# Attention and FFN layer on eight cores: the weights' low bits read by ScalarE and VectorE in place of GpSimd

### What does this kernel compute?

```python
# x: (2, 2048, 256), 16 heads of 16 features
q, k, v = heads(x @ Wq), heads(x @ Wk), heads(x @ Wv)
qc, kc = q - mean(q), k - mean(k)                      # over the 16 features
scores = qc @ kc.T / 16 + var(q)[:, None] * var(k)[None, :] / 16
x1 = layernorm(x + (softmax(scores) @ v) @ Wo)
h = silu(x1 @ w1.T * w1_s) * (x1 @ w2.T * w2_s)        # 1024 features
h = gelu(h @ h1.T * h1_s); h = gelu(h @ h2.T * h2_s)   # weights are ternary times 8
out = layernorm(x1 + h @ w3.T * w3_s)
```

### What does the change do?

GpSimd no longer looks at the chunks, it only moves them. The first 12 chunks are read by ScalarE in halves (512 elements, a copy to a scratch tile that keeps the sum of the row), one half behind the fourth exponential of the second to fifth quad of the pairs 2 to 7: 24 looks. The other 10 chunks are read by VectorE with one `reduce_max` each, behind the last row maximum: 4 ahead of the first division of gathered sums, 3 between the two divisions, 3 behind. The flag is then a maximum, not a sum of all chunks. `WARM_START` goes from 28 products to 18. The copy of a pair's sums goes behind the fourth exponential of the next pair's first quad.

```diff
--- before.py
+++ after.py
@@ -197,11 +197,15 @@
 K_ITEMS = [[ITEM_AT[("F", 2 + KC * tile + c)] for c in range(KC)] + [ITEM_AT[("var", tile)]] for tile in range(2)]
 SQ = 4
 STAGE = 4
-WARM_START, WARM_NORM = 28, (12, 4, 3, 1, 5)
+WARM_START, WARM_NORM = 18, (12, 4, 3, 1, 5)
 FRING = 4
 RAW = 4
 CHECK = 1024
 W_STAGE = 2
+LOOKS = 12
+LOOK_QUADS = [g for g in range(QUADS) if g // 8 >= PAIRS - LOOKS // 2 and g % 8 in (1, 2, 3, 4)]
+LOOK_AT = {4 * g + 3: k for k, g in enumerate(LOOK_QUADS)}
+assert len(LOOK_AT) == 2 * LOOKS
 
 
 def build_layer(nc, t):
@@ -288,7 +292,9 @@
         headsT = sb("headsT", [P, EC, BANK], F32)
         res = sb("res", [P, QT, E], F32)
         x1T_at = place_at[0]
-        low_sum, low_here = [at(name, [P, CHECK], F32, x1T_at + i * CHECK * 4) for i, name in enumerate(("low_sum", "low_here"))]
+        low_junk = at("low_junk", [P, CHECK // 2], BF16, x1T_at)
+        low_sum = at("low_sum", [P, 2 * LOOKS], F32, x1T_at + CHECK)
+        low_max = at("low_max", [P, 1 + len(chunks) - LOOKS], I32, x1T_at + CHECK + 4 * 64)
         x1T = sb("x1T", [P, 2, EC, BANK], F32R)
         qneg = [[at(f"qneg{p}{side}", [P, NQ], BF16, spare_at + (2 * p + side) * NQ * 2) for side in range(2)] for p in range(2)]
         above = [at(f"above{i}", [P, BANK], F32, spare_at + 4 * NQ * 2 + i * BANK * 4) for i in range(D_RING)]
@@ -354,7 +360,7 @@
             sem("res_made"), sem("mean_made"), sem("squared"), sem("std_made"), sem("rstd_made"))
         x1_made, x1T_in_psum, x1T_hi, x1T_lo = sem("x1_made"), sem("x1T_in_psum"), sem("x1T_hi"), sem("x1T_lo")
         w_staged, w_landed = [sem(f"w_staged{i}") for i in range(W_STAGE)], [sem(f"w_landed{i}") for i in range(W_STAGE)]
-        looked_at, worst_made, worst_landed, flag_set = sem("looked_at"), sem("worst_made"), sem("worst_landed"), sem("flag_set")
+        looked_at, checked, worst_made, worst_landed, flag_set = sem("looked_at"), sem("checked"), sem("worst_made"), sem("worst_landed"), sem("flag_set")
         up_made, gate_made, raw_made = sem("up_made"), sem("gate_made"), sem("raw_made")
         hi1_made, lo1_made = sem("hi1_made"), sem("lo1_made")
         layer_made = [sem(f"layer{i}_made") for i in range(2)]
@@ -461,10 +467,10 @@
                 sp.dma_start(t["out"][j], yout[:, j, :]).then_inc(out_stored, DMA)
             sp.wait_ge(out_stored, QT * DMA)
 
-        def low_half(m):
+        def low_half(m, part=slice(0, CHECK)):
 
             n, lo = chunks[m]
-            return weights[n][:, :, :].rearrange("p c o -> p (c o)")[:, lo:lo + CHECK].bitcast(U16)[:, ::2]
+            return weights[n][:, :, :].rearrange("p c o -> p (c o)")[:, lo:lo + CHECK][:, part].bitcast(U16)[:, ::2]
 
         def chunk_landed(eng, m):
             eng.wait_ge(w_landed[m % W_STAGE], (m // W_STAGE + 1) * DMA)
@@ -478,19 +484,6 @@
                     pool.wait_ge(unit_free, UNITS)
                 pool.dma_start(weights[n][:, :, :].rearrange("p c o -> p (c o)")[:, lo:lo + CHECK].bitcast(F32),
                                w_stage[i][:, :]).then_inc(w_landed[i], DMA)
-
-            def look_at(m):
-
-                chunk_landed(pool, m)
-                if m == 0:
-                    pool.wait_ge(neg_made, 4)
-                    pool.wait_ge(lo_made, len(ITEMS))
-                    nc.gpsimd.tensor_copy(low_sum[:, :], low_half(m)).then_inc(looked_at, 1)
-                    return
-                pool.wait_ge(looked_at, 2 * m - 1)
-                nc.gpsimd.tensor_copy(low_here[:, :], low_half(m)).then_inc(looked_at, 1)
-                pool.wait_ge(looked_at, 2 * m)
-                nc.gpsimd.tensor_tensor(low_sum[:, :], low_sum[:, :], low_here[:, :], ALU.add).then_inc(looked_at, 1)
 
             for i in range(SLOTS):
                 for side in range(2):
@@ -533,11 +526,7 @@
                 pool.dma_start(w_stage[i][:, :], t["w"][n].rearrange("p c o -> p (c o)")[:, lo:lo + CHECK]).then_inc(w_staged[i], DMA)
                 if m:
                     move(m - 1)
-                if m > 1:
-                    look_at(m - 2)
             move(len(chunks) - 1)
-            look_at(len(chunks) - 2)
-            look_at(len(chunks) - 1)
 
         def row_bank(i):
             return ps_row[:, i % RRING * BANK:(i % RRING + 1) * BANK]
@@ -650,10 +639,19 @@
                     nc.scalar.activation(probs[g % 2][:, e, :], col_bank[COL_BANK[4 * g + e]][:, :], ACT.Exp).then_inc(exp_done, 1)
                     if e == 3 and g in MAX_AFTER:
                         copy_max(MAX_AFTER[g])
-                    if e == 2:
+                    if e == 3:
                         for n, (_, _, last) in enumerate(SUMS):
                             if last == g - 1:
                                 copy_sum(n)
+                    if 4 * g + e in LOOK_AT:
+                        k = LOOK_AT[4 * g + e]
+                        if k:
+                            act.wait_ge(looked_at, k)
+                        else:
+                            act.wait_ge(lo_made, len(ITEMS))
+                        chunk_landed(act, k // 2)
+                        nc.scalar.activation(low_junk[:, :], low_half(k // 2, slice(k % 2 * CHECK // 2, (k % 2 + 1) * CHECK // 2)), ACT.Copy,
+                                             accum_out=low_sum[:, k:k + 1]).then_inc(looked_at, 1)
             copy_sum(len(SUMS) - 1)
 
             act.wait_ge(eps_set, 2)
@@ -813,10 +811,24 @@
             sums = group_sum[:, 0:2, :]
             nc.vector.tensor_copy(pick[:, 0, :].rearrange("p (g d) -> p g d", g=2), sums[:, :, 0:D]).then_inc(picked, 1)
             nc.vector.tensor_copy(pick[:, 1, :].rearrange("p (g d) -> p g d", g=2), sums[:, :, D:VD].to_broadcast([P, 2, D])).then_inc(picked, 1)
-            for _, (c, pairs) in sorted(GATHERS.items()):
-                normalise_gathered(c, pairs)
-            dve.wait_ge(looked_at, 2 * len(chunks) - 1)
-            nc.vector.reduce_max(worst_low[:, :], low_sum[:, :], AX_X).then_inc(worst_made, 1)
+            def look(k):
+
+                chunk_landed(dve, k)
+                nc.vector.reduce_max(low_max[:, 1 + k - LOOKS:2 + k - LOOKS], low_half(k), AX_X).then_inc(checked, 1)
+
+            (c0, pairs0), (c1, pairs1) = [GATHERS[g] for g in sorted(GATHERS)]
+            for k in range(LOOKS, LOOKS + 4):
+                look(k)
+            normalise_gathered(c0, pairs0)
+            for k in range(LOOKS + 4, LOOKS + 7):
+                look(k)
+            normalise_gathered(c1, pairs1)
+            for k in range(LOOKS + 7, len(chunks)):
+                look(k)
+            dve.wait_ge(looked_at, 2 * LOOKS)
+            nc.vector.reduce_max(low_max[:, 0:1], low_sum[:, :], AX_X).then_inc(checked, 1)
+            dve.wait_ge(checked, 1 + len(chunks) - LOOKS)
+            nc.vector.reduce_max(worst_low[:, :], low_max[:, :], AX_X).then_inc(worst_made, 1)
             dve.wait_ge(turned, 1)
             nc.vector.reciprocal(rden[:, :, :], turned_view[:, :, :, D]).then_inc(den_made, 1)
             dve.wait_ge(den_made, len(GATHERS) + 1)
@@ -1167,7 +1179,7 @@
 
 
             pe.wait_ge(flag_set, 1)
-            some = pe.value_load(flag[0:1, 0:1], min_val=0, max_val=LOW_HALF * len(chunks))
+            some = pe.value_load(flag[0:1, 0:1], min_val=0, max_val=LOW_HALF * CHECK)
 
             def ffn(whole):
```

### What does the profiler show before the change?

One profiled execution on the slowest core, in us unless ns is written; L12 is line 12 of the kernel. 1 busy time (PEld: TensorE's weight loads), 2 busy tenths in 40 slices (PEclk: granted clock), 3 DMA queues, 4 the chain that ended last, 5 costly groups with the idle time before them and its releaser, 6 DMA issues.

```text
span 360.3 us, 5282 instructions; the slowest of 8 cores (353.8 to 360.3 us)
## 1 busy us (share of the span) xinstructions
PE 335.8 (93%) x1953; PEld 160.0 (44%) x1953; DVE 228.1 (63%) x411; ACT 225.4 (63%) x425; POOL 125.3 (35%) x130
## 2 busy tenths in 40 slices
PE   7999999898998999989979989999959999999994
PEld 5344543232232222222323323322448888888884
DVE  5866247689789888898988979845144731121225
ACT  1776366666767777776868868898644642423343
POOL 9749012638646757386477250000000000000000
PEclk9888778687788888888989989999998999999998
DMA  7665775875774865766756700000000000000001
GB/s 183 230 213 117 232 228 180 197 249 162 219 211 117 232 191 172 208 178 214 230 125 199 203 9 0 2 0 2 0 5 2 0 0 2 0 1 2 0 0 58
DMA packets 17969, 41.18 MB, mean 114 GB/s; under 512 B 2966, under 2 KB 9198, under 8 KB 17942
## 3 DMA queue, kind: packets, MB, share of 16 engines
q0 software_dynamic: 7040, 23.80, 22.4%
q1 hardware_dynamic: 10902, 17.01, 16.5%
HBM read 24.32 MB, written 4.95 MB: 81 GB/s over the span
## 4 chain that ended last, share of the span: by engine, by line
PE 73%; DVE 9%; ACT 8%; DMA 4%; issue 2%; SPq 2%; ACTq 0%; DVEq 0%
PE ps_row L1182 20%; PE ps_sum L1056 15%; PE ps_col L1033 9%; PE ps_row L1002 6%; PE ps_col L902 6%; PE ps_col L928 4%; DVE part_max L759 4%; ACT probs L650 4%; DMA Q<-q_rows 3%; PE ps_row L1033 2%; DVE max_part L774 2%; DMA x_in<-in_x_keys 2%; PE ps_col L1182 2%; ACT Q L600 1%; PE ps_col L1044 1%
## 5 line engine op out<-in xcount | busy, mean ns | idle before, releaser
L759 DVE TENSOR_REDUCE part_max<-ps_row 128x1 f32<-128x512 f32 x216 | 135.2, 684 | 20.7 <-PE ps_row L1002 20.2
L650 ACT ACTIVATE probs<-ps_col 128x512 f32<-128x512 f32 x192 | 101.3, 597 | 37.2 <-PE ps_col L1033 34.6
L1002 PE MATMUL ps_row<-K,Q 54*128 54x512 bf16 x216 | 75.7, 425 | 8.6 <-DVE part_max L759 6.1
L1033 PE MATMUL ps_col<-Q,K 54*128 54x512 bf16 x324 | 81.6, 428 | 0.1
L1056 PE MATMUL ps_sum<-probs,V 128*17 128x512 f32 x512 | 75.4, 664 | 0.6 <-ACT probs L650 0.6
L1182 PE MATMUL ps_row<-hid,weights 128*128 128x512 f32 x256 | 59.7, 395 | 0.0
L1033 PEld LDWEIGHTS ps_col<-Q,K 54*128 54x128 bf16 x324 | 26.5, 96 | 70.6 <-ACT probs L650 46.2
L1182 PEld LDWEIGHTS ps_row<-hid,weights 128*128 128x128 f32 x256 | 48.2, 188 | 11.3
L493 POOL TENSOR_TENSOR low_sum<-low_sum,low_here 128x1024 f32<-128x1024 f32 x21 | 49.4, 2351 | 1.8
L1033 PE MATMUL ps_row<-Q,K 54*128 54x512 bf16 x108 | 45.9, 425 | 2.1 <-ACT probs L650 2.1
L861 DVE TENSOR_TENSOR hid<-raw,hid 128x512 fp32r<-128x512 f32 x24 | 16.5, 689 | 48.3 <-ACT hid L705 48.2
(11 more groups left out here) (123 smaller groups left out, 349.0 us busy)
## 6 DMA issues: line engine op xcount, KB each, us to landing
weights<-w_stage POOLq DMA_DIRECT2D x22, 512.0 KB, 6.0
w_stage<-in_ffn_h POOLq DMA_DIRECT2D x16, 512.0 KB, 4.8
K<-k_rows SPq DMA_DIRECT2D x16, 216.0 KB
k_rows<-stage SPq DMA_DIRECT2D x8, 384.0 KB, 6.4
w_stage<-in_ffn_w POOLq DMA_DIRECT2D x6, 512.0 KB, 5.6
K<-k_rows SPq DMA_DIRECT2D x16, 144.0 KB
x_in<-in_x_keys SPq DMA_DIRECT2D x4, 512.0 KB, 8.2
K<-k_rows SPq DMA_DIRECT2D x16, 72.0 KB
```

Of the source, the lines that this page charges most:

```text
L650: nc.scalar.activation(probs[g % 2][:, e, :], col_bank[COL_BANK[4 * g + e]][:, :], ACT.Exp).then_inc(exp_done, 1)
L759: nc.vector.reduce_max(part_max[:, p, side, tile, c:c + 1], row_bank(RING_AT[("row", n)]), AX_X).then_inc(row_free, 1)
L1002: nc.tensor.matmul(row_bank(RING_AT[("row", n)]), Q[p % SLOTS][side][rows, tile * P:(tile + 1) * P], K[p % SLOTS][side][rows, c * BANK:(c ...
L1033: nc.tensor.matmul(col_bank[COL_BANK[k]][:, :], K[p % SLOTS][side][rows, tt * P:(tt + 1) * P], Q[p % SLOTS][side][rows, :], start=(half == ...
```

### What were the times without the change?

| what | value |
|---|---|
| median of 3 runs | 361.18 us |
| the profiled execution | 362.11 us, span of its slowest core 360.3 us |
| busy shares of the span | TensorE 93%, VectorE 63%, ScalarE 63%, GpSimd 35% |
| chain that ended last | TensorE 73%, VectorE 9%, ScalarE 8%, DMA 4% |
| granted TensorE clock, 80 to 100 us / 140 to 160 us / 220 to 230 us | 0.76 / 0.81 / 1.00 |
| GpSimd additions (128x1024), 21 of them | 2338 to 2374 ns each, from 65.3 to 210.3 us |
| GpSimd conversions (128x1024), 21 of them | 1032 to 1050 ns each |
| row maxima on VectorE, 216 of them | 679 to 694 ns each, from 66.1 to 231.3 us |
| GpSimd waiting for a chunk to land in place, 60 to 240 us | 49.8 us in 19 waits |
| first x tile: feature products begin | 7.44 us |

### What was expected?

It took VectorE's 216 row maxima to set the pace from 66 to 232 us, TensorE close behind. 361.2 + 0.7 + 0.1 - 2.1 + 0.5 = 360.4 us; it predicted 360.3 us, range 355.5 to 364.5 us.

### Faster or slower?

The kernel now needs 6.1% less time.

The changed kernel takes 345.17 us, median of 4 runs (337.76 to 355.96), against 361.89 us (358.91 to 366.54) for the kernel before on the same chip. The ratio is 0.939, 95% interval 0.926 to 0.952; it leaves out the slow runs of either kernel, and so compares 337.76 and 339.71 us with 358.91 to 362.61 us. On another chip, later, it was 340.5 us against 358.05 us. The profiled execution took 339.71 us, with a span of 337.9 us on its slowest core. In the runs of 337 to 342 us all cores keep the full clock, while in the run of 350.63 us cores 6 and 7 had a mean granted clock of 0.90 and spans of 348.4 and 348.8 us, and the others 0.97 to 0.99 and 332.8 to 339.6 us. In the run of 355.96 us it was cores 0 to 3, at 0.89 to 0.90.

A forecast was written before the change was run, and what follows sets the result against it.

The forecast's parts named there:

- Fewer warming products; a lower clock afterwards may cost 0.5 us: At the start: 18 products end about 2 us sooner, TensorE idles some 2.6 us, inputs come no sooner; +0.5 us.
- VectorE's row maxima set the pace: From 66 to 232 us: 216 maxima of 0.684 us fill about 148 of 166 us, TensorE close behind.
- GpSimd's looks are on no path: In the stretch of the maxima: removing GpSimd's looks gains nothing; maxima took 679 to 694 ns with or without them.
- The weights arrive no sooner: GpSimd's chunk moves: each is waited for by GpSimd anyway, so the weights should come no sooner; nothing expected.
- The looks on ScalarE, +0.7 us: Between ScalarE's quads: 24 looks of 0.6 to 0.7 us, mostly hidden in 1.05 us gaps; 24 times 0.03 us.
- VectorE's looks in the tail, +0.1 us: Ten looks of 1.2 us: four in a gap of 4.76 us, three in 4.12, three in idle time; +0.1 us.
- The copy of the sums, -2.1 us: On ScalarE ahead of a fourth exponential, seven times: exponential up to 0.96 us sooner, a third counted, 7 times 0.3.

### Why was the prediction wrong?

The prediction was 360.3 us (its sum gives 360.4), no change; the kernel got 16.7 us faster. The main cause is TensorE's clock. In the profiled execution of the kernel before, all eight cores ran the attention stage at a granted clock of 0.81 from about 12 us to beyond 160 us; in that of the changed kernel none did. Starting with 18 warming products in place of 28 doesn't keep the clock up every time, it makes the fall rare: some pair of cores fell in 19 of 20 executions with 28 products, and in 7 of 25 with 18. That edit alone, in the kernel before, gave 350.23 in place of 359.05 us (ratio 0.976, interval 0.953 to 0.998), and all the rest of the change, with 28 products, gave 352.67 us. Together, on their own, the two come to 8.8 + 6.4 = 15.2 us of the 16.7 to 17.6 us that the whole change brings.

Sorted by the clock, the times say the same. Without a fallen pair the changed kernel took 337.8 to 341.9 us, and the kernel before 349.3 us in its only such execution. With one the changed kernel took 350.6 to 356.0 us, and the kernel before 357.0 us and more.

- **"Fewer warming products; a lower clock afterwards may cost 0.5 us."** This is the step that failed. The products at the start are slower, as said (12 of them took up to 8.4 us in place of 5.5), but this costs nothing that lasts: the first row maximum came 2.8 to 7.5 us earlier, not later. The term of +0.5 us stood for a gain of about 9 us, as what the shorter warming mostly spares is the fall of the clock at 12 us. With the same 18 products started 2 us later, cores fell in all six executions; in the profiled one four cores made their first products fast and fell to 0.81, and took 348.3 to 348.8 us; three of the four others kept the clock and took 335.3 to 337.5 us, and the last, with a clock dip around 120 to 140 us, 342.2 us. The granted clock was there to read before (0.76 to 0.81 from 80 to 160 us at a busy TensorE, 1.00 after 220 us), and I took them as given. A clock that changes through a kernel is a term of the sum.
- **"VectorE's row maxima set the pace."** Wrong at the low clock, right at the full one. In the changed kernel with 28 warming products, on a core at 0.81, TensorE is busy 19.87 of 20 us and VectorE 17.21; at 1.00 VectorE is busy 19.2 to 19.3 us. Dividing 148 by 166 us showed that VectorE was nearly full, and not that TensorE, at that clock, was less so.
- **"GpSimd's looks are on no path."** Wrong. The maxima read PSUM and are not slowed, as said (675 to 694 ns in both kernels). The eight small casts behind them are: up to 2.34 us in place of 0.17 us, those that are held until a conversion or an addition of GpSimd ends. With those looks put back into the changed kernel it took 345.61 in place of 340.5 us. The page before showed `DVE max_part` with 2% of the chain that ended last, about 7 us, for an operation on 8 elements; a row like that asks for its instances. The page "SBUF — State Buffer" of the Trainium skill, section "SBUF: two separate sides", says that VectorE, in a 2-port mode or with two SBUF inputs, shares a pair of ports with GpSimd, that the instruction which starts first locks it for its whole length and that the other fully blocks. The trace agrees on the block: the held casts and subtractions end within 0.04 us of GpSimd's instruction. 12 of the 35 started ahead of the conversion that they waited for, but behind the start of a transfer that GpSimd was issuing just before it. In which mode the cast runs isn't shown.
- **"The weights arrive no sooner."** Right: GpSimd now waits 127.9 us for landings in place of 49.8, its last move was issued at 209.8 us in place of 199.7, and DMA traffic ends at about 213 us in place of 207 by the slices of the page.
- **The looks on ScalarE, +0.7 us.** In agreement, but not measured by itself: they took 0.71 us each by the page, and a quad with one takes 2.52 us beside 2.51. The gap that was to hide them was 1.05 us at the low clock and is 0.45 us at the full one, so that they still fit is in part luck.
- **VectorE's looks in the tail, +0.1 us.** Right: four took 4.59 us, three 3.46 us, and both divisions still waited for TensorE.
- **The copy of the sums, -2.1 us.** Right as far as is shown: with it put back the kernel took 342.31 in place of 340.5 us, with ranges that overlap, and the stretch of the maxima grew by 2.0 us.

So of the 17 us, about 9 (the shorter warming alone) to 11 (what the other two leave) are the clock and the start, 5 GpSimd's looks, 2 the copy.

### What stays open

Why fast first products lead to the fall wasn't tried by itself: no kernel changed only their speed. In all 32 executions in which cores fell they fell in twos, 0 with 1, 2 with 3, and so on. In the run of 28 products with the rest of the change, cores 6 and 7 kept the clock while 4 and 5 fell, though 12 first products took 5.39 us on core 6 as on core 4 (6.16 us on core 7, 5.50 on core 5). In single cores of the changed kernel fast first products did no harm (core 4 at 12 products in 5.8 us, beside core 5 at 8.4 us). Nor does the clock row tell at which level the first products ran: in the changed kernel it reads 0.50 between 8 and 11 us on core 6, where 12 took 7.1 us, and 1.00 on core 5, where they took 8.4 us. Whether the memsets, the loads and VectorE's work in the same microseconds have a part in it is open.

### What carries over to other kernels?

Read the granted clock by stretches before anything else, and find the moment at which it falls: a choice in the first ten microseconds can set the pace of the next 150, and more warming is not always better. Look at the maximum, not the mean, of tiny VectorE instructions wherever GpSimd works on SBUF: one that lasts until a GpSimd instruction ends is held by it, however short the others are. And where two engines are both over 85% busy, ask which of them would be full at the clock that was granted.

### What did the runs show of the hardware?

- The clock fell to 0.81 at 11 to 13 us, or between 25 and 30 us, and came back between 160 and 190 us with TensorE still busy (9.56 of 10 us from 190 to 200 us on core 1 before). It fell for two cores together while others of the same four kept 1.00 (with the late warming cores 2 to 5 fell, 0, 1, 6 and 7 did not; one pair of a die alone in 23 of 32 executions). The page "TensorE: Matmul & The Clock Gate" of the Trainium skill, section "Seeing it yourself", tells of a peak-current limiter that takes a whole die to 13/16 of the clock once three of its cores run dense products, and holds it while the load lasts. The level agrees (0.81); the whole die and the holding do not.
- A cast of 128 by 8 elements on VectorE lasted up to 2.35 us beside a GpSimd addition of 2.34 us, and the subtraction of two such tiles up to 2.34 us. Conversions of 1.05 us hold them too, and 12 of the 22 casts and subtractions so held in the kernel before had started 0.07 to 0.53 us ahead of the conversion, while GpSimd issued a transfer; why they were held from then on is open. Maxima from PSUM beside the same additions stayed within 694 ns.
- A ScalarE look of 512 elements out of every second uint16 took 0.65 to 0.77 us and its sum 0.2 to 0.3 us more, largely overlapped with the next instruction.
